# Transposed adjacency kept by output tile, and the second graph's inputs asked for sooner, in a four-layer graph network on eight cores

### What does this kernel compute?

```python
def gated(x, adj, theta, W_h, W_t, b_t):              # layers 0 and 2
    norm = ((jnp.sum(jnp.abs(adj), -1) + 1e-6) ** -0.5)[..., None]   # layer 2: without abs
    f_hom = jnp.einsum('bnd,de->bne', x, theta) * norm
    f_hom = jnp.einsum('bnm,bmd->bnd', adj, f_hom) * norm
    gate = jax.nn.sigmoid(x @ W_t + b_t)
    return jax.nn.elu(gate * f_hom + (1.0 - gate) * (x @ W_h))

def chain(h, adj, W, conv_w, conv_b):                 # layer 1: three products, one after another
    curr = jnp.einsum('bni,oi->bno', h, W)
    adj_norm = adj / (adj.sum(axis=2, keepdims=True) + 1e-9)
    out = conv_w[0] * curr
    for k in range(1, 4):
        curr = jnp.einsum('bnm,bmo->bno', adj_norm, curr)
        out = out + conv_w[k] * curr
    return leaky_relu(out + conv_b[0], 0.2)

def last(x, adj, weight, bias):                       # layer 3
    return jnp.einsum('bnm,bmo->bno', adj, x @ weight) + bias

x = layernorm(x + layer(x, adj))                      # after each layer
```

### What does the change do?

The host now lays the transposed adjacency out so that the tile with index t on the chip holds all that output tile t needs: its columns m x 128 to (m + 1) x 128 are contraction tile m. The product's blocks and the final product's operand are indexed accordingly (the latter reads four or two pieces of 128 columns, 1024 apart, instead of one run), and TensorE waits for tile t when it opens output tile t, not for tile m. For the first graph two output tiles are begun together instead of three. The x of graph 1 is asked for behind tile 2 instead of 4, its rows behind tile 3 instead of 6, and one more of its row tiles is tested within product one. On GpSimd the plain norms of the first chain step are found in the middle of the step behind it.

```diff
--- before.py
+++ after.py
@@ -59,7 +59,7 @@
 
 FIRST_LOADS = ([0], [1, 2, 3, 4, 5, 6, 7])
 SECOND_LOADS = ((0, 0), (0, 4), (4, 8))
-X_BEHIND, ROWS_BEHIND = 4, 6
+X_BEHIND, ROWS_BEHIND = 2, 3
 
 
 MARK_BEFORE = (7, 6)
@@ -73,10 +73,10 @@
 
 LOOKS = ({(0, False, 0): [0, 1], (0, False, 1): [2, 3], (0, False, 2): [4], (0, False, 3): [5], (0, False, 4): [6],
           (0, False, 5): [7]},
-         {(0, True, 5): [0], (0, True, 6): [1], (0, True, 7): [2], (1, False, 0): [3], (1, False, 1): [4],
-          (1, False, 2): [5], (1, False, 3): [6], (1, False, 4): [7]})
-
-BEGUN_TOGETHER = (3, 3, 2, 2, 2, 2, 2, 2)
+         {(0, True, 3): [0], (0, True, 5): [1], (0, True, 6): [2], (0, True, 7): [3], (1, False, 0): [4],
+          (1, False, 1): [5], (1, False, 2): [6], (1, False, 3): [7]})
+
+BEGUN_TOGETHER = (2, 3, 2, 2, 2, 2, 2, 2)
 
 
 def products_in(layer):
@@ -577,13 +577,13 @@
                         add_marks(step)
                     if m == 0:
                         bank_free(step, stage, t)
+                        if step.layer == 0 and not general:
+
+                            pe.wait_ge(*adj_there(step.slot, t))
                     if t == 0:
 
                         pe.wait_ge(dve_f.sem, dve_f.at(step, stage * T + m + 1))
-                        if step.layer == 0 and not general:
-
-                            pe.wait_ge(*adj_there(step.slot, m))
-                    block = adj[step.slot][:, m, t * P:(t + 1) * P]
+                    block = adj[step.slot][:, t, m * P:(m + 1) * P]
                     if in_halves(step, stage):
                         f = f_parts[:, :, f_buffer(step, stage), m, :]
                         if general:
@@ -640,10 +640,11 @@
                             pe.wait_ge(dve_part.sem, dve_part.at(step, m // 2 + 1))
                         for part in (f_hi, f_lo):
                             f = part[:, f_buffer(step, 0), m, k * P:(k + 1) * P]
-                            block = adj[step.slot][:, m, first * P:end * P]
+                            block = adj[step.slot][:, first:end, m * P:(m + 1) * P]
                             if general:
                                 block, f = block.bitcast(F32), f.bitcast(F32)
-                            last = nc.tensor.matmul(unit_bank(step, i)[:, at:at + width], f, block,
+                            to = unit_bank(step, i)[:, at:at + width].rearrange("p (t n) -> p t n", n=P)
+                            last = nc.tensor.matmul(to, f, block,
                                                     start=(m == 0 and part is f_hi),
                                                     stop=(m == T - 1 and part is f_lo))
                 last.then_inc(pe_unit.sem, 1)
@@ -1478,6 +1479,8 @@
                         inverse_deviation(before, 2 + u // 2)
                     if before is not None and step.gated and step.layer and u == 0:
                         inverse_deviation(before, 3)
+                if step.place == SLOTS + 1:
+                    find_plain_norms(step.before())
                 if step.layer == 0:
                     for u in range(PAIRS):
                         gates(step, u)
@@ -1501,7 +1504,7 @@
                 inverse_deviation(step, 1)
                 if step.layer == CHAIN:
                     add_low(step, 7)
-                if step.layer == CHAIN:
+                if step.place == SLOTS + 1:
                     find_plain_norms(step)
 
             done, one, two = FRONT[-1], FINAL[0], FINAL[1]
@@ -1541,7 +1544,7 @@
 
 
     x = np.ascontiguousarray(x.reshape(B, 2, T // 2, P, D).transpose(0, 1, 3, 2, 4))
-    adj_t = np.ascontiguousarray(adj.transpose(0, 2, 1)).reshape(B, T, P, N)
+    adj_t = np.ascontiguousarray(adj.reshape(B, T, P, T, P).transpose(0, 1, 4, 3, 2)).reshape(B, T, P, N)
     adj_rows = adj.reshape(B, T, P, N)
     stacked = np.stack([np.asarray(inputs[name]).T if name == "L1_gnn_W" else np.asarray(inputs[name])
                         for name in WEIGHTS])
```

### Where does the old version spend its time?

How to read it: one execution, slowest core, us unless ns; L and a number is a source line. 1 busy time by engine, 2 the same in 40 slices (tenths; PEclk the granted TensorE clock), 3 DMA queues, 4 the chain that set the end, 5 groups by cost and what they waited for, 6 DMA issues and landing times.

```text
span 310.1 us, 5168 instructions; the slowest of 8 cores (306.1 to 310.1 us)
## 1 busy us (share of the span) xinstructions
PE 289.5 (93%) x1736; PEld 256.6 (83%) x1736; DVE 223.8 (72%) x507; ACT 188.8 (61%) x416; POOL 128.0 (41%) x221
## 2 busy tenths in 40 slices
PE   2799799899989999999989999999999999999991
PEld 2688699688988888889867888889998999788991
DVE  0698069987996879578596658784797569984574
ACT  2689628898588684445545434597369874644342
POOL 0153614645741100147960024745033322877653
PEclk9999979999999999999999999999999999999997
DMA  6999999792000000000000000000000000000043
GB/s 177 312 330 354 329 315 323 206 319 103 2 0 1 2 0 0 0 2 1 3 0 0 0 2 1 0 2 0 2 2 0 3 0 2 0 0 2 0 172 106
DMA packets 6845, 23.84 MB, mean 77 GB/s; under 512 B 672, under 2 KB 1056, under 8 KB 6560
## 3 DMA queue, kind: packets, MB, share of 16 engines
q1 hardware_dynamic: 4608, 15.08, 15.0%
q0 software_dynamic: 2208, 8.39, 8.5%
HBM read 21.37 MB, written 2.10 MB: 76 GB/s over the span
## 4 chain that ended last, share of the span: by engine, by line
PE 60%; DVE 9%; DMA 9%; POOL 8%; ACT 6%; issue 5%; SPq 1%; POOLq 0%; DVEq 0%; ACTq 0%
PE product_ps L591 21%; PE product_ps L596 13%; PE product_ps L646 9%; PE x_ps L524 6%; DMA adj<-in_adj_t 5%; DMA stage_adj<-in_adj_rows 4%; PE product_ps L524 2%; PE turn_ps L481 2%; PE logit_ps L538 2%; PE product_ps L538 2%; POOL side L1421 1%; ACT f_parts L776 1%; PE x_ps L682 1%; POOL side L1439 1%; POOL rstd L1401 1%
## 5 line engine op out<-in xcount | busy, mean ns | idle before, releaser
L591 PE MATMUL product_ps<-f_parts,adj 128*128 128x512 f32 x384 | 90.3, 392 | 1.4 <-DVE gate L1157 1.4
L591 PEld LDWEIGHTS product_ps<-f_parts,adj 128*128 128x128 f32 x384 | 71.2, 188 | 16.5 <-DVE gate L1157 2.2
L596 PE MATMUL product_ps<-f_parts,adj 128*128 128x256 f32 x512 | 68.5, 290 | 2.1 <-DMA adj<-in_adj_t 1.8
L596 PEld LDWEIGHTS product_ps<-f_parts,adj 128*128 128x128 f32 x512 | 64.1, 195 | 3.5 <-issue 2.1
L847 ACT ACTIVATE x<-y,shift,rstd 128x256 f32<-128x256 f32 x62 | 33.8, 593 | 34.4 <-POOL shift L1403 34.4
L1397 POOL TENSOR_SCALAR rstd<-mean_var 128x2 f32<-128x2 f32 x31 | 8.0, 259 | 67.8 <-DVE mean_var L1258 62.5
L1439 POOL TENSOR_TENSOR side<-side,gate 128x256 f32<-128x256 f32 x16 | 12.2, 768 | 53.8 <-DVE side L1185 53.8
L646 PE MATMUL product_ps<-adj,f_parts 128*128 128x512 f32 (+1 forms) x160 | 30.5, 348 | 0.2 <-DVE f_parts L1086 0.2
L646 PEld LDWEIGHTS product_ps<-adj,f_parts 128*128 128x128 f32 x160 | 25.6, 190 | 4.2 <-DVE f_parts L1086 0.6
L524 PE MATMUL x_ps<-w_hi,xt_hi 128*128 128x512 f32 (+1 forms) x64 | 24.6, 385 | 3.0 <-DVE w_lo L1264 2.8
L738 ACT ACTIVATE xt_hi<-turn_ps 128x512 fp32r<-128x512 f32 x24 | 14.1, 595 | 20.5 <-PE turn_ps L481 20.5
(11 more groups left out here) (147 smaller groups left out, 641.7 us busy)
## 6 DMA issues: line engine op xcount, KB each, us to landing
stage_adj<-in_adj_rows SPq DMA_DIRECT2D x16, 512.0 KB, 9.0
adj<-in_adj_t POOLq DMA_DIRECT2D x8, 512.0 KB, 9.6
adj<-in_adj_t POOLq DMA_DIRECT2D x2, 2048.0 KB, 13.4
x<-in_x SPq DMA_DIRECT2D x4, 512.0 KB, 7.8
stage_adj<-in_late SPq DMA_DIRECT2D x1, 1024.0 KB, 4.8
out<-x SPq DMA_DIRECT2D x1, 1024.0 KB, 4.3
out<-x SPq DMA_DIRECT2D x3, 256.0 KB, 2.6
gate<-in_wide SPq DMA_DIRECT2D x1, 512.0 KB, 6.7
```

Of the source, the lines that this page charges most:

```text
L591: last = nc.tensor.matmul(whole_bank(step, stage, t), block, f, start=m == 0, stop=m == T - 1)
L596: last = nc.tensor.matmul(product_bank(step, stage, t), block, f, start=(m == 0 and part is f_hi), stop=(m == T - 1 and part is f_lo))
```

### How long did it take before?

| | before |
|---|---|
| time, median of 3 (lowest to highest) | 309.69 us (309.67 to 309.77) |
| profiled execution, time | 311.96 us |
| profiled execution, span of its slowest core (core 3) | 310.1 us |
| spans of cores 0 to 7 | 308.2, 306.3, 306.7, 310.1, 309.0, 306.4, 307.6, 306.1 us |
| granted TensorE clock, cores 0 to 7 | 0.995, 0.998, 0.995, 0.988, 0.995, 0.996, 0.997, 0.994 |
| TensorE matmul busy (core 3) | 289.5 us, 93% |
| TensorE weight load busy | 256.6 us, 83% |
| VectorE / ScalarE / GpSimd busy | 223.8 / 188.8 / 128.0 us |
| HBM read, written | 21.37 MB, 2.10 MB |

### Did it help?

The edit cost 1.5% of the run time.

The changed kernel is slower: 314.33 us (median of 5 runs, 313.49 to 314.94) against 309.69 us, a ratio of 1.0148 (95% interval 1.0131 to 1.0164).

What follows compares the result with a forecast made beforehand. It took TensorE waits and clock, then ScalarE until 72 us, then TensorE as bounds. Core 3 wins up to 4.4 of 310.1 us, the others 1 to 2 of 306.1 to 309.0, setting near 307: forecast 306.9 us, range 304.9 to 309.2.

Steps and rivals of the forecast that it cites:

- one row test leaves the later stage for product one: Stage from 52.5 to 72 us, held by ScalarE: moving one test (1.04 us of ScalarE) to product one wins about 1 us.
- VectorE pays the test's 1.14 us there and comes out even: Product one of the first graph: VectorE's 1.14 us more is offset by a sooner first output, netting to nearly nothing.
- What the prediction set against the cost: Product one: VectorE's first output ready about 1.3 us sooner, as two tiles are begun together instead of three.
- its way to the slower side: Product one: late adjacency tiles 3 to 7 stop TensorE and drop its clock, final products 0.9 us slower; 310.6 us, slower 0.06.
- TensorE no longer waits for an adjacency tile: Product one, slowest core: both waits, 0.30 and 1.49 us, should go although x and rows share the DMA.
- The final products with their operand in pieces of 128 columns: Final products, 30.5 us of matmuls: in the slower case they run 3% slower, 0.9 us.
- the waits and the clock drop of core 3, 3.4 us: Product one, slowest core: waits of 0.30 and 1.49 us and 1.6 us of lower clock go, together 3.4 us.
- the rest of the span is only shifted: After the first 72 us: the rest, bound by TensorE, only shifts; no size of its own.
- moving the plain norms on GpSimd changes nothing: Plain norms on GpSimd: moving them changes nothing that ends the span.

### Why was the prediction wrong?

The prediction was that the kernel would become faster, 306.9 us; it became 1.48% slower, 314.33 us.

**The main cause.** The second graph's first row test (VectorE tests the bits of a tile of 128 rows of the adjacency, ScalarE sums it) was put two output tiles sooner into the first graph's product with its adjacency, at output tile 3. VectorE comes to it at 35.9 to 37.8 us; its rows land at 41.3 to 43.2 us. VectorE stands still for 3.8 to 7.3 us, depending on the core, with finished outputs of the product behind the test. Shown: with the places of the row tests alone put back, the ratio to the kernel before is 1.0003 (0.9972 to 1.0034), and with those places alone changed in the kernel before it is 1.0121 (1.0072 to 1.0169). With VectorE's and ScalarE's part always moved together, their shares are open. The Trainium skill, "PSUM — Partial Sum Buffer", section "Engine vs sequencer instructions", calls the queues of ScalarE and VectorE strict FIFO; by that rule an output that is ready can't be read while the test waits. The trace agrees: on the slowest core the output ready at 37.9 us was read at 43.24.

**The step that failed.** The prediction said that one row test leaves the later stage for product one, where ScalarE has room, and that this is worth about 1 us, while VectorE pays the test's 1.14 us there and comes out even. It priced a test by its duration, and never asked when its data are there. The trace of the kernel before held the answer: the rows were issued at 34.5 to 36.5 us and landed at 41.3 to 43.9 us (42.4 in the mean), and VectorE of core 1, where they landed at 41.3, would have come to the new place at about 38.5. In its old place the test ran at 44.9 us there, with no wait, after 5.1 us of other work. The room that the engines had in product one was real, but it lay before the rows came. What the prediction set against the cost made it worse: the first output was read not 1.3 but 2.9 us sooner (34.3 us after 37.2, mean of the cores), and VectorE so came to the missing rows sooner still. The 1 us did not show either: on the three cores whose lower clock fell before it, the stage from the second graph's first weight matmul to its product took 19.5 to 19.6 us, where on seven of the eight cores before it took 18.5.

**A second price, not foreseen on this path: the clock.** The late outputs make TensorE wait, 2.3 to 2.9 us for a free result bank at the second graph's weights (1.3 to 1.4 before) and 1.3 to 3.7 us in all before it transposes that graph's x. Behind one of these waits each core runs at the lower of TensorE's two clock levels for a while. In the windows from 36 to 67 us the shortfall of the granted clock times their length is 1.7 to 1.8 us on every core (core 7: 0.19 x 9); before, only core 3 had it. With the row tests put back, no core has it. In the kernel before with the early test alone, two cores (5 and 7) had the same 2.9 us wait but kept the full clock; their stage took 20.1 us where that of the six others took 21.4 to 21.5. The clock is about half of the 3.2 us by which the second graph's product begins later in the mean (71.4 us after 68.2). The prediction did name such a drop, as its way to the slower side, but hung it on a late tile of the transposed adjacency, which never came.

**Right: TensorE no longer waits for an adjacency tile.** With the transposed adjacency kept by output tile no core waited for one after the change, though x and rows were asked for sooner. The final products with their operand in pieces of 128 columns cost nothing: 348 ns each before and after.

**Wrong in worth: the waits and the clock drop of core 3, 3.4 us, as a gain.** They were read on the slowest core of an execution that took 311.96 us where the median is 309.69. The seven other cores of that same trace waited only 0.3 to 1.1 us for adjacency tiles, and none of them had the clock drop. Such cores did come last in other executions: in 12 of 30 later ones of the kernel before, the slowest core had a mean granted clock of 0.991 or less, as the cores of the changed kernel have with one drop each (0.987 to 0.991). With only the layout and two tiles begun together changed, that was so in none of 9 executions. Still the slowest core's span was no shorter there (309.9 us in the mean, and 309.8 in the kernel before in the same session): another core was as late.

**Wrong: that the rest of the span is only shifted by what is won ahead of it.** With only the layout and the two tiles begun together kept, the second graph's weights began 1.0 us sooner, and the time was 1.0006 of before (0.9985 to 1.0026). The stage from those weights to the second graph's product grew from 18.8 to 19.5 us. ScalarE waited 0.2 to 2.9 us in it for rows, on all eight cores, and the DMA engines moved 313 to 321 GB/s (core 0) up to 67 us, with a busy share of 1.04 and 1.06. With the sooner transfers and only the row tests put back, the weights began 1.8 us sooner and that stage took 20.3 us. So the gain was given back where ScalarE and VectorE wait for rows that come no sooner. This is read from the traces and not isolated: they are of different sessions, and the transfers of the later one were some 3% slower from 28 to 48 us (310 GB/s after 321).

**Asking sooner for x and rows won no time.** With x and rows asked for as late as before and the early row test kept, the first rows were issued 5.3 us later and tested 1.2 us later, and the time did not change measurably (1.0157, 1.0126 to 1.0187, beside 1.0148). Between two kernels of one session, 4.6 us of later issue moved the landing by 0.3 us (43.0 to 43.3). The landing had been expected to move by 3 to 4 us in that run, the same error again: a place in full queues is no landing time.

**That moving the plain norms on GpSimd changes nothing was half right.** The time can't tell it: with the norms back the ratio was 1.0133 (1.0109 to 1.0156), and with norms and row tests back 1.0015 (0.9992 to 1.0037). In the traces it splits the cores: from the second chain step's weights to the next layer's they take 52.3 to 52.4 us or 53.8 to 54.3 us, and 53.0 to 53.7 with the norms as before. On the slower ones an 0.16 us operation of VectorE takes 0.75, until a GpSimd operation that began 0.01 to 0.02 us before it is through, and the next one takes 0.99 behind another. Three cores of the kernel before had the first of these too; there the next operation then took 0.18 us, and with the norms moved it takes 0.99. The mean over the cores did not change (53.3 us with the norms moved and as before). The Trainium skill, "SBUF — State Buffer", section "SBUF: two separate sides", has the port pair that the two engines share as an exclusive lock for whoever starts first, held for the whole instruction, where VectorE's operation has two inputs in SBUF and GpSimd's reads SBUF. By that rule VectorE's end should coincide with GpSimd's; the trace agrees (146.08 and 146.06 us), though on other cores a GpSimd operation that began less than 0.01 us ahead did not hold VectorE's up (0.16 us). The three slowest cores of the profiled execution (312.2, 312.5, 312.2 us) are all on the losing side of this race, some 1 us above what they would have taken; that this shows in the metric was not shown.

What stays open: whether a test at a place between, such as tile 4, would win something, and the exact size of the loss. The changed kernel itself was measured in one session only, against a kernel before that took 309.69 us there and 311.35 to 311.81 us later; the three later kernels with the early test lost 1.2 to 1.6%.

### What carries over to other kernels?

Before moving work sooner on an in-order engine, look up when its data land and when the engine gets there: a short operation on late data costs the wait, and everything queued behind it, not its duration. In this kernel, with the DMA engines full, issuing 4.6 us sooner moved a landing by 0.3 us, and reaching the stage behind 1.0 us sooner did not end the kernel sooner. And read a wait that is to be removed on all cores: the slowest core of one profile can hold a wait that the others do not have, and without it another core can be as late.

### What did the runs show of the hardware?

- The lower clock level followed one wait of TensorE on each of the eight cores: a wait of 2.93 us on five of them, of 3.71, 2.42 and 1.86 us on the others, and it cost 1.7 to 1.8 us each time. It did not follow every wait of such a length: 2.57 us on core 1, and 2.31 to 2.45 us on the three others later on, left the clock at 1.00, and so did waits of 2.93 to 2.94 us on cores 5 and 7 of two other kernels with the early test. Waits of 1.3 to 1.4 us in the kernel before left it at 1.00; on core 3 of the kernel before, idle times of 0.30 and then 1.49 us amid a thin stretch (1.01 us busy of 2.50) were followed by 0.65.
- With the DMA engines full (a busy share of 1.0 or more, about 305 to 335 GB/s), 4.6 us of earlier issue bought 0.3 us of earlier landing between two kernels of one session, and 4.4 us bought 0.3 us between the kernel before and the changed one (issued at 35.3 and 30.9 us, landed at 42.4 and 42.1).
- In the traces of the kernel before and the changed one, VectorE's small operation (128x8, two inputs) took 0.74 to 0.75 us on the seven cores where a GpSimd operation had begun 0.01 to 0.02 us before it, and 0.16 on the nine where GpSimd's began after it or at most 0.01 us ahead. With what followed, that moved a core of the changed kernel by 1.4 to 2.0 us.
